# Attention and ranking on 8 cores: tanh written over the keys in PSUM, a 4 KB scratch for the software queues, seven item slots

**Profiler page.** How to read it: one execution, slowest core, us unless ns; L and a number is a source line. 1 busy time by engine, 2 the same in 40 slices (tenths; PEclk the granted TensorE clock), 3 DMA queues, 4 the chain that set the end, 5 groups by cost and what they waited for, 6 DMA issues and landing times.

```text
span 408.1 us, 6264 instructions; the slowest of 8 cores (404.4 to 408.1 us)
## 1 busy us (share of the span) xinstructions
PE 381.1 (93%) x2020; PEld 318.4 (78%) x2020; DVE 281.9 (69%) x843; ACT 239.2 (59%) x581; POOL 90.6 (22%) x104
## 2 busy tenths in 40 slices
PE   0899999999999999999999999999999999999950
PEld 0899797997997979979979799799799896333320
DVE  0368876888588685885885858869979997322233
ACT  2377565686686675775775747747756765122222
POOL 3074002121123032230331222312334320000000
PEclk9999999999999999999999999999999999999995
DMA  7999599999832733228238282293484357999938
GB/s 180 327 329 262 178 283 330 348 299 303 283 118 92 239 101 103 82 91 279 81 94 273 83 286 81 82 294 113 120 253 160 109 215 276 296 337 331 350 101 314
DMA packets 20609, 86.48 MB, mean 212 GB/s; under 512 B 5696, under 2 KB 8160, under 8 KB 14176
## 3 DMA queue, kind: packets, MB, share of 16 engines
q1 hardware_dynamic: 17088, 81.67, 61.3%
q0 software_dynamic: 2384, 3.23, 3.2%
q10 hardware_dynamic: 1104, 1.18, 1.0%
HBM read 81.26 MB, written 4.81 MB: 211 GB/s over the span
## 4 chain that ended last, share of the span: by engine, by line
PE 85%; DMA 10%; ACT 1%; DVE 1%; issue 0%; ACTq 0%; SPq 0%
PE k_ps L671 70%; PE logit_ps L700 13%; DMA items<-items_l 7%; DMA ue_raw<-ue_l 2%; PE score_ps L683 2%; PE logit_ps L710 1%; ACT logits L491 1%; DVE x L545 1%; ACT logits L482 0%; ACTq L495 0%; ACT x_hi L392 0%; DVE logits L625 0%; ACT ue_hi L444 0%; DVE neg_max L537 0%; ACT attn L417 0%
## 5 line engine op out<-in xcount | busy, mean ns | idle before, releaser
L671 PE MATMUL k_ps<-x_hi,ue_hi 128*128 128x400 f32 x512 | 178.0, 348 | 11.2 <-ACT x_hi L392 11.2
L671 PE MATMUL k_ps<-x_lo,ue_hi 128*128 128x400 f32 x512 | 177.4, 346 | 0.0
L671 PE MATMUL k_ps<-x_hi,ue_lo 128*128 128x400 f32 x512 | 177.2, 346 | 0.0
L429 ACT ACTIVATE th<-k_ps,q_t 128x200 f32<-128x200 f32 x256 | 92.3, 420 | 64.1 <-PE k_ps L671 63.2
L671 PEld LDWEIGHTS k_ps<-x_hi,ue_hi 128*128 128x128 f32 x512 | 96.7, 189 | 19.5 <-ACT ue_hi L444 11.2
L528 DVE SCALAR_TENSOR_TENSOR weighted<-th,ve,weighted 128x400 f32<-128x400 f32 x96 | 62.5, 651 | 55.3 <-ACT weighted L438 39.6
L671 PEld LDWEIGHTS k_ps<-x_hi,ue_lo 128*128 128x128 f32 x512 | 97.3, 190 | 0.0
L671 PEld LDWEIGHTS k_ps<-x_lo,ue_hi 128*128 128x128 f32 x512 | 96.6, 189 | 0.0
L352 POOL DMA_INDIRECT mask_bias<-masked_const,where x50 | 53.7, 1074 | 175.0 <-DMA mask_bias<-masked_const,where 171.2
L700 PE MATMUL logit_ps<-items,cat 128*64 128x512 f32 (+1 forms) x416 | 87.4, 570 | 1.9 <-DMA items<-items_l 1.4
L545 DVE CUSTOM_DVE_ANT_0 x<-x,attn 128x200 f32<-128x200 f32 x256 | 82.3, 376 | 0.7 <-ACT attn L417 0.6
(11 more groups left out here) (62 smaller groups left out, 149.4 us busy)
## 6 DMA issues: line engine op xcount, KB each, us to landing
items<-items_l SPq DMA_DIRECT2D x48, 1024.0 KB, 13.1
x<-x_l SPq DMA_DIRECT2D x31, 800.0 KB, 6.4
probs_out<-logits SPq DMA_DIRECT2D x7, 256.0 KB, 4.1
mask_bias<-logits POOLq DMA_DIRECT2D x1, 1562.5 KB, 15.6
mask_now<-mask_bias POOLq DMA_DIRECT2D x12, 128.0 KB, 3.4
we_raw<-we_l SPq DMA_DIRECT2D x1, 1024.0 KB, 10.8
items<-items_end SPq DMA_DIRECT2D x4, 212.0 KB, 16.3
x<-x_l SPq DMA_DIRECT2D x2, 400.0 KB, 6.2
```

What stands on the lines that cost most here:

```text
L429: made = nc.scalar.activation(th[:, m, cols], k_ps[:, m, cols], ACT.Tanh, bias=q_t[:, m, row:row + 1])
L671: made = nc.tensor.matmul(k_ps[:, m, 0:COLS], weights[:, k, w], moving[:, k], start=(k == 0 and n == 0), stop=(k == KT - 1 and n == 2))
```

**Starting point.**

- time, median of 3 (lowest, highest): 410.04 us (409.76, 410.85)
- profiled execution, its own time: 409.98 us
- its span, slowest core (core 5): 408.1 us
- spans of cores 0 to 7: 405.4, 407.0, 404.4, 406.2, 406.2, 408.1, 407.6, 406.2 us
- granted TensorE clock, cores 0 to 7: 0.985 to 0.989
- busy: TensorE, VectorE, ScalarE, GpSimd: 381.1, 281.9, 239.2, 90.6 us
- chain that ended last: TensorE 85%, DMA 10%, ScalarE 1%, VectorE 1%
- late products on core 5: 350.44 us to 394.4 us

**Reference program.**

```python
q = last_memory @ We.T                                   # (512, 512)
k = jnp.einsum('bsh,ih->bsi', all_memory, Ue)            # B=512, S=200, H=512
score = jnp.einsum('bsh,h->bs', jnp.tanh(q[:, None, :] + k), Ve[0])
attn = jax.nn.softmax(score, axis=1)
ctx = jnp.einsum('bs,bsh->bh', attn, all_memory)
cat = jnp.concatenate([ctx, last_memory], axis=1)        # (512, 1024)
logits = cat @ item_matrix_transpose                     # 12500 items
logits = logits.at[rows, mask].set(-1000000000.0)        # 50 masked items a row
return jax.nn.softmax(logits, axis=1)
```

**Change tried.**

`th` is no longer a buffer of its own but a view of the four key banks, and tanh writes where it reads. The next step's keys therefore wait until the weighing has read the bank, in place of until tanh has read it, and tanh no longer waits for the previous step's weighing. The scratch memory of the software DMA queues is given as 4096 bytes (it was the default of 16 KB). `RING` is 7, so that the ring has seven slots of 16 KB a partition; `we_raw` and `ue_raw`, which lie over its last two slots, move with it, and so do the order of the slots and the places in the load queue.

```diff
-RING = 6
+RING = 7
@@
-        th = sb("th", [P, KT, COLS], F32)
@@
         k_ps = ctx.enter_context(nc.psum_tensor("k_ps", [P, KT, 512], F32))
+        th = k_ps[:, :, 0:COLS]
@@ def tanh(t, m):
                 act.wait_ge(keys_made, t * KT + m + 1)
-                if t >= 1 and m > 0:
-
-                    act.wait_ge(weighted_made, (t - 1) * (KT - 1) + m)
                 for g in range(STEP_ROWS):
...
-                    made = nc.scalar.activation(th[:, m, cols], k_ps[:, m, cols], ACT.Tanh,
+                    made = nc.scalar.activation(th[:, m, cols], th[:, m, cols], ACT.Tanh,
                                                 bias=q_t[:, m, row:row + 1])
@@ def keys(t, m):
-                if t > 0:
-
-                    pe.wait_ge(tanh_made, (t - 1) * KT + m + 1)
+                if t > 0 and m == 0:
+
+                    pe.wait_ge(weighed_first, t)
+                elif t > 0:
+
+                    pe.wait_ge(weighted_made, (t - 1) * (KT - 1) + m)
                 else:
...
@@ def kernel(...):
-    nc = bacc.Bacc("TRN2", target_bir_lowering=False, num_devices=1)
+    nc = bacc.Bacc("TRN2", target_bir_lowering=False, num_devices=1, dynamic_dma_scratch_size=4096)
```

**After the run.** Run time went down by 0.53%.

The kernel after the change takes 408.49 us (median of 7 runs, 407.91 to 408.85), beside 411.19 us of the kernel before in the same rounds; the ratio is 0.9947, 95% interval 0.9936 to 0.9958. So the change is 0.4 to 0.5% faster, by these ratios 1.6 to 2.2 us, a small gain and clear of the noise. One of the 7 runs of the kernel before took 462.25 us, the other six 409.76 to 411.26; the ratios use fast runs alone, in which neither half of the chip's cores ran longer at a lower clock.

A forecast was written before the change was run, and what follows sets the result against it. TensorE was taken to bound the kernel, busy 100.00 of 100 us in the steps. Banks and scratch counted nothing, the seventh slot 1.0 us: 410.0 - 1.0 = 409.0 us, range 407.9 to 410.5.

The forecast's parts named there:

- TensorE never waits for a bank: In the steps: the weighing ends at 40.69 us, the fourth tanh starts at 43.47; 2.8 us of slack, costing TensorE nothing.
- The slot can return only TensorE's waits for items: In the late stretch: the seventh slot returns at most TensorE's waits for items; slowest core gains 1.1 us, 1.0 counted.
- The waits come off the slowest core's span one for one: Whole span: 1.4 us of waits take 408.1 to 406.7 us; core 6, waiting 0.6 us, goes from 407.6 to 407.0.
- The banks bring nothing: In the steps: ScalarE's lost waits bring nothing; PSUM in place of SBUF moves a 0.74 us tanh pair a few hundredths.
- The scratch touches nothing that ends late: Smaller scratch touches GpSimd's transfers only; its last mask addition starts at 334.57 us, before the late products.
- The likeliest case: Whole kernel: 409.0 us; chances 0.53 within 0.3%, 0.36 faster by over 0.3%, 0.11 slower by over 0.3%.
- The way in which it might have been slower: Longer bank holds stall TensorE 0.1 us in each of 31 later steps: 412.0 us; slower by over 0.3%, chance 0.11.

**Why the prediction was right in its direction and slot, and short on the banks.**

The main cause of the measured gain, 408.5 us after against 410 to 411 us before, is two separate savings. One is the seventh slot: it ends TensorE's waits for items behind the steps. With everything of the change but the slot the kernel took 409.06 us, with the slot 408.07 us, and the ratio of the two is 0.9974, 1.0 to 1.1 us. The other is tanh in the key banks: alone, with six slots and the old scratch, it took 408.62 us beside 409.32, ratio 0.9982 (0.9973 to 0.9991), some 0.7 us, by the interval 0.4 to 1.1 us. Which is the larger isn't shown: with seven slots and the small scratch but tanh still in SBUF, the kernel took 408.67 us beside 409.32, ratio 0.9993 (0.9982 to 1.0004).

Point by point:

- *TensorE never waits for a bank.* Right. The weighing of the first bank ended at 41.06 us and the bank was needed at about 43.9 us, 2.8 us of slack as before, and no wait for a weighing is in the trace.
- *The slot can return only TensorE's waits for items, 1.1 us on the slowest core, 1.0 counted.* Right in mechanism, and the size agrees with the one pair of kernels that differ by the slot alone and hold tanh in the banks; with tanh in SBUF the slot showed less. The stretch from the first late product to the maximum's matmul was 43.00 to 45.24 us on the cores before; with seven slots it is 42.99 to 43.01 us on all 24 cores of three traces. Halving the width of the last five full blocks' loads, with six slots, gives the same 43.00 us, so the supply of items was what bent it.
- *The waits come off the slowest core's span one for one.* This was taken for granted, and two errors met in it. The two waits of 1.4 us in all had cost 1.87 us of stretch on core 5. But behind it, from the maximum's matmul to the end, core 5 took 13.2 us in place of 12.8, and on the mean of 8 cores the stretch fell by 1.02 us and the end grew by 0.51 us. That 1.0 us was forecast and 1.0 us measured for the slot is in part luck.
- *The banks bring nothing ("nor do the waits that ScalarE loses bring anything", and a tanh pair moves by a few hundredths).* This is the step that failed. It put the term at zero and measured was 0.7 us. It looked at TensorE's and ScalarE's steady rhythm only, and left out what reading tanh from PSUM does to VectorE beside GpSimd. With tanh in SBUF a weighing that met one of GpSimd's 1.2 us mask additions lasted up to 1.55 us; with tanh in PSUM none of 96 on any of 32 cores in four traces lasted over 637 ns. That such collisions cost time was shown apart: the kernel before with its mask additions cut to 8 columns took 408.97 us beside 409.74, ratio 0.9976 (0.9967 to 0.9986), and its steps were free of stalls on all cores.
- *How much of the 0.7 us is those collisions* is not settled. Stalls of TensorE beside a mask addition remain with tanh in the banks, for the pooling, the fold and the split still read two operands of SBUF. The steps' mean, first to last scores matmul, is 313.38 us over four traces with tanh in SBUF and full additions, and 313.21 us over four with tanh in PSUM: some 0.2 us of the 0.7. ScalarE's own part in the steps is seen on the cores without a stall: 312.93 us at the least with tanh in PSUM, 312.96 us with tanh in SBUF, so its shorter tanh (420 to 391 ns) and the dropped wait are worth 0.03 us there. The slowest core feels stalls more than the mean does, but the rest isn't placed, and the pair of kernels meant to settle it was not comparable.
- *The scratch touches nothing that ends late.* It isn't seen to gain: alone 1.0013 (0.9999 to 1.0027). But that the mask additions end before the late products was read from one core. Before the change the last of them started at 361.3 us on core 1, 12 us into its late products, and after it at 377.5 us on core 5 in place of 334.6 us. In the profiled run after the change an addition fell on the last step's chain on cores 1 and 5 (TensorE's 1.2 us wait before the last scores matmul, 0.3 us on the other six). Waits of 0.7 to 1.3 us at this place are also on two of 8 cores with the small scratch alone, and on one with tanh in the banks alone, so this isn't tied to the whole change. No late product waited for a mask addition: core 5's waits of that execution name none behind the steps.
- *The likeliest case and the range.* 409.0 us was forecast and 408.49 us measured, inside 407.9 to 410.5. The change was however most likely put within 0.3% (0.53, against 0.36 for faster), and it was faster by 0.4 to 0.5%, chiefly for the want of the banks' term. The way in which it might have been slower, TensorE stalled by the banks, didn't happen on any core.

This is the collision on the last step's chain after the change, core 5. The split that the scores matmul needs (L516) could start at about 344.7 us, when ScalarE's copy is done, and starts at 345.64 us, behind a pooling instruction that took 1.30 us in place of 0.36:

```profile
343.99 1.39 POOL L372 TENSOR_TENSOR logits<-logits,mask_now 128x512 f32<-128x512 f32 x1 [6.21 <-DMA mask_now<-mask_bias]
...
344.12 0.54 ACT L408 ACTIVATE score_parts<-weighted 64x400 fp32r<-64x400 f32 x1 [0.63 <-DVE weighted L511]
...
344.30 1.30 DVE L543 CUSTOM_DVE_ANT_0 x<-x,attn 128x200 f32<-128x200 f32 x1
...
345.64 0.57 DVE L516 TENSOR_TENSOR score_parts<-weighted,score_parts 64x400 fp32r<-64x400 f32 x1
```

**What to carry to other kernels.**

Where one engine is busy nearly throughout, the stretch that deeper buffering shortens gives back its listed waits for data and a little more, here 1.87 us for 1.4 us of waits; read them on every core, for the slowest after the change may be another, and look at what follows, for here 0.4 us of it went again in the output at the end. When a tile moves from SBUF to PSUM, look at who else uses VectorE's time: compare the longest instruction of a group with its median (here 1534 against 635 ns), and look for GpSimd's work at those moments. And measure the kernel before again beside each experiment: it lay at 409.3 to 411.2 us on four occasions, as much apart as the whole gain.

**What the runs showed of the hardware.**

A GpSimd addition of 128x512 elements (1.16 us) held up VectorE instructions that read two operands of SBUF by 0.7 to 1.0 us (1.31 and 1.53 us in place of 0.63, 1.56 in place of 0.57), and not the one that read one of its two from PSUM (0.63 us wholly within such an addition, and none over 0.64 us on 32 cores). ScalarE was faster with PSUM as its target or source: tanh 420 to 393 ns in the median (PSUM to PSUM in place of PSUM to SBUF), the first weighing 628 to 589 ns (read from PSUM in place of SBUF). VectorE's weighing had the same median from PSUM as from SBUF, 633 against 634 ns. By the Trainium skill, page "Perfetto Trace Analysis", section "Optimizing Scalar/DVE Operations", the data-access overhead of one instruction is about 42 ns less on PSUM than on SBUF for ScalarE and about 65 ns more for VectorE. The first is near the 27 and 39 ns seen here; the second isn't seen where one of VectorE's two tensor inputs moved: for this instruction the measurement decides.
